# Down-projection of a routed feed-forward layer: token rows as output, W2 as the moving operand, the bias as a broadcast row, and the root of the variance ahead of the scatters

## The chip, the cores and the metric

The kernel runs on one core of one Trainium2 chip. The metric is the time of one execution on the device, in microseconds (us). Three timed runs of the kernel before gave 731.15, 731.3 and 731.71 us; their median is 731.3. One further execution was profiled and took 731.2 us.

A core has five engines with a queue each: TensorE (PE in the profile; its weight loads are listed as PEld), VectorE (DVE), ScalarE (ACT), GpSimd (POOL) and SyncE (SP, which here only issues transfers). PE writes only to PSUM; SBUF is the working memory. Engines wait for each other through semaphores.

## What is computed

One transformer block on 128 sequences of 64 tokens with 128 features: self-attention, strided cross-attention, and a feed-forward layer in which each token uses one of four experts. Each of the three parts ends in a layer norm. The part that matters here is the last one, cut to its core:

```python
gate_logits = jnp.einsum('bld,de->ble', x, Wg) + bg
idx = jnp.argmax(jax.nn.softmax(gate_logits, axis=-1), axis=-1)
h = jnp.einsum('bld,edf->belf', x, W1) + b1[None, :, None, :]
h = jax.nn.gelu(h, approximate=False)
y = jnp.einsum('belf,efd->beld', h, W2) + b2[None, :, None, :]
out = jnp.einsum('beld,ble->bld', y, one_hot(idx, 4))
x = _layernorm(x + out, axis=-1)
```

Everything is float32; a token has 128 features, the hidden layer 512.

## The kernel before, in words

The program has three stretches. A short setup loads constants and weights. Then 64 tiles of 128 tokens go through both attentions in a software pipeline (`steps`), at whose end each token row is scattered, with its token number, to a region of its expert in DRAM (`routed_rows`). Then the feed-forward layer runs over 19 blocks of 512 rows (`BLOCKS`), each of which belongs to one expert; `block_steps` is its pipeline over blocks, with three stages: in step j, block `x_ = j` is loaded and transposed, block `h_ = j - 1` is multiplied, block `z_ = j - 2` is finished.

The order on every engine is written out by hand: each engine runs its own list of instructions, and `after(engine, semaphore, n)` makes it wait until the producer of tile n has counted up.

What one block does before the change:

- SP loads the 512 rows (`xr`, L354) and the expert's packed weights W1, W2, b1, b2 (`wr`, L347).
- PE transposes the rows into a PSUM bank (L567), DVE copies them to `xrT` (L944).
- PE computes the hidden layer in four chunks of 128 features (L541, `hidden`), W1 stationary and the 512 tokens moving; ACT applies gelu with b1 as a per-partition bias (L676) into `gl`.
- PE computes the down-projection (L545, `down`): W2 chunk stationary, `gl` chunk moving, four products accumulated into one bank. Its output has features on partitions and the 512 tokens along the free axis.
- DVE adds b2 per partition and moves this to SBUF as `yT` (L923); PE transposes it back to token rows in a further bank (L558); DVE adds the residual rows (L927, `rr`), takes the statistics (L930, L935), adds epsilon (L938, `ve`) and converts the token numbers (L940, `ids`).
- POOL takes the root (L1046, a power of -0.5), DVE normalises (L948, `on`), and POOL scatters the rows to their places in `out` with four indirect DMAs (L1051). In POOL's queue the order for a block is root, wait for `on`, four scatters; then the root of the next block.

In the setup, SP issues the loads of constants one after the other, ending with the small bias columns (L302, L303), ten pad loads (L307 to L314) and then the first input tiles. PE folds small weights (L377 to L382) and waits for pads and the first tile before its first step (L394). DVE scales a bias (L698) and copies the folded weights. POOL fills some columns (L964, L969) and waits.

The order of the block on POOL is the only thing that a sentence says badly:

```python
after(pool, S.ve3_done, z_)
after(pool, S.on_done, z_ - 2)
tt(rstd3[k % 2][:], ve3[k % 2][:], K.half[:, 0:BK], ALU.pow).then_inc(S.rstd3_done, 1)
carry(pool, cst_loaded)
after(pool, S.on_done, z_)
after(pool, S.ids_done, z_)
for q in range(BK):
    Q.indirect_dma_start(out, ...)
```

Of the kernel before, what the change touches and what calls it, by code (L numbers as in the profile page):

```python
# [8 lines left out]
F32 = mybir.dt.float32  # L9
BF16 = mybir.dt.bfloat16  # L10
I32 = mybir.dt.int32
ALU = mybir.AluOpType
# [160 lines left out]
def build(nc, x, xT_in, cT_in, consts, wqaT, wqb, wkvaT, wkvb, wsmall, brow, brows, wpack, out):  # L173
# [3 lines left out]
    cT_t = cT_in.rearrange("d (t p) -> t d p", p=P)  # L177

    with ExitStack() as ctx:
# [16 lines left out]
        wqkv = sb("wqkv", [P, QKW + G * DH])  # L196
        bout_b, bo_b, bg_b = sb("bout_b", [P, E]), sb("bo_b", [P, E]), sb("bg_b", [P, EXPERTS])
        bk_c, bq_c, bqs = sb("bk_c", [P, 1]), sb("bq_c", [P, 1]), sb("bqs", [P, 1])
        tri16, ones16 = sb("tri16", [P, P], BF16), sb("ones16", [P, P], BF16)
# [36 lines left out]
        wr = ring("wr", 4, [P, WCOLS])  # L236
        xrT, yT = ring("xrT", 2, [P, BLOCK]), ring("yT", 2, [P, BLOCK])
        gl = ring("gl", 2, [P, FC, BLOCK])
# [17 lines left out]
            pe4 base pj rp ipos id  # L256
            xrT_ps xrT_sb h_ps gelu_done y_ps yT_sb yb_ps res_done st3_done mv3_done ve3_done rstd3_done on_done ids_done
            w_ps w_sb bv_ps bo_done setup_v setup_p sched_v ends_done expert_done sched_done""".split()
        S = namedtuple("Semaphores", names)(*[sem(n) for n in names])
# [32 lines left out]
        def _(sp):  # L292
# [9 lines left out]
            sp.dma_start(bk_c[:], brow[0:1, 0:E].rearrange("o (p c) -> (o p) c", c=1)).then_inc(bcol_loaded, 16)  # L302
            sp.dma_start(bq_c[:], brow[0:1, E:2 * E].rearrange("o (p c) -> (o p) c", c=1)).then_inc(bcol_loaded, 16)  # L303
            qlo, qhi = _C["qkpad"]
            vlo, vhi = _C["vpad"]
# [28 lines left out]


            sp.wait_ge(S.ends_done, 1)
            for e in range(EXPERTS):
# [5 lines left out]
            def load_weights(j, k):  # L343
                if live(j, BLOCKS):
                    expert = sp.value_load(sched_i[0:1, 0, bass.ds(j, 1)], min_val=0, max_val=EXPERTS - 1)
                    after(sp, S.yT_sb, j - 4)
                    sp.dma_start(wr[k % 4][:], wpack[expert]).then_inc(w_loaded[k % 4], 16)  # L347

            def load_rows(j, k, i):
# [19 lines left out]
        def _(pe):  # L369
# [19 lines left out]
            def step(t, k, i):  # L389
# [125 lines left out]
                if live(u):  # L515
# [4 lines left out]
                    m.then_inc(S.pT1, 1)  # L520

            steps(pe, step)

# [9 lines left out]
            def block_step(j, k, i):  # L533
# [8 lines left out]

                def down(fc):
                    after(pe, S.gelu_done, h_ * FC + fc)
                    m = mm([bC, bD][(k - 1) % 2][:], hw_[:, FF + fc * E:FF + (fc + 1) * E], hg[:, fc, :], start=(fc == 0), stop=(fc == FC - 1))  # L545
                    if fc == FC - 1:
                        m.then_inc(S.y_ps, 1)

                if live(h_, BLOCKS):
                    after_dma(pe, w_loaded[(k - 1) % 4], i + (k - 1) // 4)  # L550
                    after(pe, S.xrT_sb, h_)
                    hidden(0)
                    hidden(1)
                if live(z_, BLOCKS):
                    after(pe, S.yT_sb, z_)
                    after(pe, S.res_done, z_ - 1)
                    for q in range(BK):
                        m = tr(bE[:, q * P:(q + 1) * P], yT[k % 2][:, q * P:(q + 1) * P], K.ident)  # L558
                    m.then_inc(S.yb_ps, 1)
                if live(h_, BLOCKS):  # L560
                    hidden(2)
                    hidden(3)
# [6 lines left out]
                if live(h_, BLOCKS):  # L569
                    after(pe, S.yT_sb, h_ - 2)  # L570
                    for fc in range(FC):
                        down(fc)

            block_steps(pe, block_step, 2)


        @block.scalar
        def _(act):
            cp = nc.scalar.copy

            def step(t, k, i):
# [79 lines left out]
                if live(u):  # L661
                    after(act, S.pT1, u)
                    cp(pT1[s % 2][:], ps2[:]).then_inc(S.pTc1, 1)  # L663

            act.wait_ge(pads_loaded, 160)
            act.wait_ge(S.setup_v, 10)
            steps(act, step)

            def block_step(j, k, i):
                h_ = j - 1  # L670
                if live(h_, BLOCKS):
                    after_dma(act, w_loaded[(k - 1) % 4], i + (k - 1) // 4)
# [10 lines left out]
        def _(dve):  # L683
# [12 lines left out]
            V.tensor_copy(base[1][:], K.ebase).then_inc(S.setup_v, 1)  # L696
            dve.wait_ge(bcol_loaded, 32)
            V.tensor_scalar(bqs[:], bq_c[:], SCALE, None, ALU.mult).then_inc(S.setup_v, 1)  # L698
# [257 lines left out]
        def _(pool):  # L956
# [84 lines left out]
            def block_step(j, k, i):  # L1041
                z_ = j - 2
                if live(z_, BLOCKS):
# [6 lines left out]
                    for q in range(BK):  # L1050
                        Q.indirect_dma_start(out, bass.IndirectOffsetOnAxis(ids[(k - 2) % 4][:, q:q + 1], 0), on[(k - 2) % 4][:, q, :], None,  # L1051
                                             bounds_check=TOKENS - 1, oob_is_err=False).then_inc(stored[(k - 2) % 4], 16)

# [47 lines left out]
```

## Time and profile before

| | us |
|---|---|
| median of three runs | 731.3 (731.15 to 731.71) |
| the profiled execution | 731.2 |
| its span, from the first to the last instruction | 729.2 |
| setup, until PE's first step (L394) | 0 to 15.2 |
| attention tiles and routing | 15.2 to 552 |
| feed-forward blocks, until the last scatter is issued | 552 to 720.7 |
| landing of the last scatters and the program's end | 720.7 to 729.2 |
| busy: PE, DVE, ACT, POOL | 664.9 (91%), 576.5 (79%), 522.4 (72%), 460.3 (63%) |

How to read it: a page of the profile gives the busy time of each engine, and the granted clock of TensorE as a share of its full speed. The windows split the same numbers by stretches of time. The timeline lists instructions in order: start, duration, engine, line, operation, output and inputs, how many were merged, and in brackets how long the engine had been idle and what ended it. A duration of a matrix instruction includes its latency; the distance between two starts is what it costs in a row. Times in the tables are counted from the span's start.

### The profile page before, as it was taken

What the parts mean: (1) busy time and instruction counts of PE and PEld (TensorE: products, weight loads), DVE (VectorE), ACT (ScalarE), POOL (GpSimd) and SP (SyncE); (2) the same over time, 40 slices, a digit from 0 to 9 for tenths busy, and PEclk for the clock granted to TensorE, in tenths of its full rate; (3) what the DMA queues carried; (4) which work ended last, traced back from release to release, by engine and by line L of the source; (5) the groups of instructions that cost most, each with busy time, mean ns of one, the idle gap of its engine ahead of it and who ended that gap; (6) DMA issues with size and microseconds to landing.
All of it is one profiled execution on the core that took longest, in us unless ns stands there. A gap on an engine that the chain in (4) does not pass through costs nothing. (4 is left out here: it accounts for less than half of the span.)

```text
span 729.2 us, 20549 instructions
## 1 busy us (share of the span) xinstructions
PE 664.9 (91%) x6116; PEld 540.8 (74%) x6116; DVE 576.5 (79%) x2432; ACT 522.4 (72%) x1870; POOL 460.3 (63%) x821
## 2 busy tenths in 40 slices
PE   2999999999999999999999999999726999999970
PEld 1789999999999999999999999998513444444430
DVE  1589999999999999999999999999731556655550
ACT  0799999999999999999999999999302433333320
POOL 1355667777777777777777677676650465666563
PEclk9999999999999999999999999999956999999995
DMA  5101011111111110110110110120035444444210
GB/s 184 30 28 31 25 35 38 34 39 35 34 36 33 33 40 29 33 40 29 33 39 29 36 36 29 39 70 8 17 98 164 132 131 121 142 119 135 63 36 11
DMA packets 41228, 41.46 MB, mean 57 GB/s; under 512 B 7181, under 2 KB 32820, under 8 KB 41056
## 3 DMA queue, kind: packets, MB, share of 16 engines
q1 hardware_dynamic: 36704, 32.40, 15.0%
q0 software_dynamic: 4480, 8.53, 3.5%
q8 instruction: 20, 0.33, 0.2%
q14 instruction: 24, 0.20, 0.1%
HBM read 30.49 MB, written 11.20 MB: 57 GB/s over the span
## 5 line engine op out<-in xcount | busy, mean ns | idle before, releaser
L676 ACT ACTIVATE gl<-ps,wr 128x512 f32<-128x512 f32 x76 | 52.1, 687 | 93.4 <-PE ps L541 92.4
L1051 POOL DMA_INDIRECT out<-on,ids x76 | 74.9, 986 | 56.6 <-issue 53.6
L1011 POOL DMA_INDIRECT routed_rows<-x,ipos x64 | 67.7, 1058 | 56.2 <-POOL x L1008 54.0
L541 PE MATMUL ps<-xrT,wr 128*128 128x512 f32 x152 | 74.1, 612 | 0.9 <-DVE xrT L944 0.9
L545 PE MATMUL ps<-gl,wr 128*128 128x512 f32 x152 | 68.4, 593 | 0.0
L632 ACT ACTIVATE pr<-ps,nmx 128x64 f32<-128x64 f32 x256 | 61.2, 348 | 1.4 <-DVE nmx L757 1.4
L650 ACT ACTIVATE pr<-ps,nmx 128x64 f32<-128x64 f32 x256 | 59.8, 324 | 0.0
L985 POOL TENSOR_TENSOR qkp<-rc,rs 64x160 f32<-64x160 f32 x64 | 33.0, 516 | 34.1 <-DVE rs L725 34.1
L1033 POOL TENSOR_TENSOR rstd<-ve,cst 128x1 f32<-128x1 f32 x64 | 36.9, 577 | 27.5 <-DVE ve L853 27.5
L948 DVE TENSOR_SCALAR on<-rr,mv,rstd 128x128 f32<-128x128 f32 x76 | 21.2, 343 | 37.5 <-POOL rstd L1046 37.5
L541 PEld LDWEIGHTS ps<-xrT,wr 128*128 128x128 f32 x152 | 28.4, 197 | 30.2 <-issue 28.3
L545 PEld LDWEIGHTS ps<-gl,wr 128*128 128x128 f32 x152 | 27.5, 190 | 27.7 <-issue 27.7
L607 ACT COPY vb<-ps 64x16 f32<-64x16 f32 x256 | 42.5, 166 | 5.3 <-DVE rs L725 1.5
L1001 POOL TENSOR_TENSOR prodT<-QK 128x128 f32<-128x128 f32 x64 | 30.4, 475 | 24.3 <-ACT QK L615 23.5
L1023 POOL TENSOR_TENSOR rstd<-ve,cst 128x1 f32<-128x1 f32 x64 | 36.7, 573 | 13.4 <-DVE ve L810 13.4
L802 DVE TENSOR_REDUCE nmx<-ps 128x8 f32<-128x512 f32 x64 | 42.2, 660 | 2.5 <-PE ps L449 2.5
L832 DVE TENSOR_TENSOR sm<-ps,nmx 128x512 f32<-128x512 f32 x64 | 43.5, 680 | 0.0
L663 ACT COPY pT<-ps 128x512 f32<-128x512 f32 x64 | 37.6, 587 | 7.8 <-PE ps L519 3.6
L1028 POOL TENSOR_TENSOR kfm<-kf,cst 128x256 f32<-128x256 f32 x64 | 38.8, 606 | 5.5 <-DVE kf L814 5.5
L465 PE MATMUL ps<-pT,vb 128*32 128x64 f32 x2048 | 41.9, 222 | 0.0
L757 DVE TENSOR_REDUCE nmx<-ps 128x8 f32<-128x512 f32 x64 | 40.1, 627 | 2.0 <-PE ps L415 1.9
L659 ACT ACTIVATE pr<-sm 128x512 f32<-128x512 f32 x64 | 40.9, 638 | 0.3 <-DVE sm L832 0.3
(172 smaller groups left out, 2394.7 us busy)
## 6 DMA issues: line engine op xcount, KB each, us to landing
wr<-wpack SPq DMA_DIRECT2D x19, 514.5 KB, 3.5
xr<-routed_rows SPq DMA_DIRECT2D x19, 264.0 KB, 2.8
xT<-xT_in SPq DMA_DIRECT2D x64, 64.0 KB, 1.9
x_in<-x SPq DMA_DIRECT2D x64, 64.0 KB, 1.8
cT<-cT_in SPq DMA_DIRECT2D x64, 64.0 KB
routed_rows<-padrows SPq DMA_DIRECT2D x7, 264.0 KB, 2.3
out<-on,ids POOLq DMA_INDIRECT x76
cst<-consts SPq DMA_DIRECT2D x1, 1129.0 KB, 5.3
```

Source lines behind the costliest of these rows:

```text
L465: m = mm(ps6[SLOT * z:SLOT * (z + 1), (2 * half + bb) * SEQ:(2 * half + bb + 1) * SEQ], vb[s % 4][:, SLOT * (2 * bb + gp):SLOT * (2 * bb + ...
L541: mm(hid[fc][:], hw_[:, fc * P:(fc + 1) * P], xrT[(k - 1) % 2][:], start=True, stop=True).then_inc(S.h_ps, 1)
L545: m = mm([bC, bD][(k - 1) % 2][:], hw_[:, FF + fc * E:FF + (fc + 1) * E], hg[:, fc, :], start=(fc == 0), stop=(fc == FC - 1))
L607: m = cp(vb[s % 4][64 * g2:64 * g2 + 64, bb * 64:(bb + 1) * 64] .rearrange("p (gp z) -> p gp z", gp=2)[:, :, g2 * 16:g2 * 16 + DH], ps1[64 ...
L632: m = nc.scalar.activation(pr1[s % 2][:, h * SEQ:(h + 1) * SEQ], ps0[:, h * SEQ:(h + 1) * SEQ], ACT.Exp, bias=nmx1[s % 4][:, h:h + 1])
L650: m = nc.scalar.activation(pr1[s % 2][:, h * SEQ:(h + 1) * SEQ], ps0[:, h * SEQ:(h + 1) * SEQ], ACT.Exp, bias=nmx1[s % 4][:, h:h + 1])
L659: nc.scalar.activation(pr0[s % 2][:], sm0[s % 2][:], ACT.Exp).then_inc(S.exp0, 1)
L676: nc.scalar.activation(gl[(k - 1) % 2][:, fc, :], hid[fc][:], ACT.Gelu, bias=wr[(k - 1) % 4][:, FF + FC * E + fc:FF + FC * E + fc + 1]).th ...
L802: V.tensor_reduce(nmx0[s % 4][:], ps1[:].rearrange("p (h k) -> p h k", k=SEQ), AX.X, ALU.max, negate=True).then_inc(S.max0, 1)
L832: tt(sm0[s % 2][:].rearrange("p (h k) -> p h k", k=SEQ), ps1[:].rearrange("p (h k) -> p h k", k=SEQ), nmx0[s % 4][:].unsqueeze(2).broadcas ...
L1011: Q.indirect_dma_start(xs, bass.IndirectOffsetOnAxis(ipos[s // 4 % 2][:, (s % 4):(s % 4) + 1], 0), x2[s % 8][:], None, bounds_check=DUMMY ...
L1051: Q.indirect_dma_start(out, bass.IndirectOffsetOnAxis(ids[(k - 2) % 4][:, q:q + 1], 0), on[(k - 2) % 4][:, q, :], None, bounds_check=TOKEN ...
```

## The change

- **The down-projection** is turned round: the `gl` chunk of 128 tokens is stationary and the W2 chunk of 128 x 128 is the moving operand, so that the output comes out as token rows. Per block there are 16 products of 128 columns in place of four of 512. The transposes of `yT`, the tile `yT` and its bank go away.
- **The bias** b2 now lies along the free axis. DVE adds it to the residual rows ahead of the product (`xrb`, into `rr`), from a tile `b2b` that SP loads for each block with every partition getting the same row; DVE then adds the product from PSUM.
- **The bias rows** do not exist in DRAM as rows that can be picked by expert together with the packed columns, so the setup makes them: SP loads the four b2 columns (`b2_c`), POOL multiplies the identity by each (`b2_d`), PE multiplies by ones, ACT copies the result (`b2_r`) and writes it to DRAM (`b2_rows`) on its own queue. PE's first step waits for that copy.
- **POOL's order**: the root of a block now stands ahead of the scatters of the block before it. For the last two blocks the old order is kept.
- Waits are adapted: SP loads weights after `y_ps` and `xrb` of four blocks before, PE and ACT wait for two loads per block.

The diff, cut to its core:

```diff
         def _(sp):
+            sp.dma_start(b2_c[:], wpack[:, :, WCOLS - FC - 1:WCOLS].rearrange("e p c -> p e c")).then_inc(bcol_loaded, 16)
...
+            sp.wait_ge(lat_loaded, 80)
             sp.wait_ge(S.ends_done, 1)
...
-                    after(sp, S.yT_sb, j - 4)
+                    after(sp, S.y_ps, j - 4)
+                    after(sp, S.xrb, j - 4)
                     sp.dma_start(wr[k % 4][:], wpack[expert]).then_inc(w_loaded[k % 4], 16)
+                    sp.dma_start(b2b[k % 4][:], b2_rows[bass.ds(expert, 1), :].broadcast_to([P, E])).then_inc(w_loaded[k % 4], 16)
...
         def _(pe):
+            pe.wait_ge(S.setup_p, 5)
+            mm(ps7[:], K.ones, b2_d[:], start=True, stop=True).then_inc(S.bv_ps, 1)
+            pe.wait_ge(S.b2_sb, 1)
             steps(pe, step)
...
-                def down(fc):
-                    after(pe, S.gelu_done, h_ * FC + fc)
-                    m = mm([bC, bD][(k - 1) % 2][:], hw_[:, FF + fc * E:FF + (fc + 1) * E], hg[:, fc, :], start=(fc == 0), stop=(fc == FC - 1))
-                    if fc == FC - 1:
+                def down(q):
+                    for fc in range(FC):
+                        if q == 0:
+                            after(pe, S.gelu_done, h_ * FC + fc)
+                        m = mm([bC, bD][(k - 1) % 2][:, q * E:(q + 1) * E], hg[:, fc, q * P:(q + 1) * P], hw_[:, FF + fc * E:FF + (fc + 1) * E],
+                               start=(fc == 0), stop=(fc == FC - 1))
+                    if q == BK - 1:
                         m.then_inc(S.y_ps, 1)
...
-                if live(z_, BLOCKS):
-                    after(pe, S.yT_sb, z_)
-                    after(pe, S.res_done, z_ - 1)
-                    for q in range(BK):
-                        m = tr(bE[:, q * P:(q + 1) * P], yT[k % 2][:, q * P:(q + 1) * P], K.ident)
-                    m.then_inc(S.yb_ps, 1)
...
-                    after(pe, S.yT_sb, h_ - 2)
-                    for fc in range(FC):
-                        down(fc)
+                    after(pe, S.res_done, h_ - 2)
+                    for q in range(BK):
+                        down(q)
...
         def _(act):
+            act.wait_ge(S.bv_ps, 2)
+            nc.scalar.copy(b2_r[:], ps7[0:1, :]).then_inc(S.b2_sb, 1)
+            act.wait_ge(S.b2_sb, 1)
+            act.dma_start(b2_rows.rearrange("(o e) d -> o (e d)", o=1), b2_r[:]).then_inc(lat_loaded, 16)
...
         def _(dve):
-            dve.wait_ge(bcol_loaded, 32)
+            dve.wait_ge(bcol_loaded, 48)
...
+                    xrow = xr[(k - 2) % 4]
+                    after_dma(dve, w_loaded[(k - 2) % 4], 2 * (i + (k - 2) // 4) + 1)
+                    tt(rr[k % 2][:], xrow[:, :, 0:E], b2b[(k - 2) % 4][:].unsqueeze(1).broadcast_to([P, BK, E]), ALU.add).then_inc(S.xrb, 1)
                     after(dve, S.y_ps, z_)
-                    after(dve, S.yb_ps, z_ - 2)
-                    V.tensor_scalar(yT[k % 2][:], [bC, bD][k % 2][:], wr[(k - 2) % 4][:, WCOLS - 1:WCOLS], None, ALU.add).then_inc(S.yT_sb, 1)
-                if live(z_, BLOCKS):
-                    xrow = xr[(k - 2) % 4]
-                    after(dve, S.yb_ps, z_)
-                    tt(rr[k % 2][:], bE[:].rearrange("p (q d) -> p q d", q=BK), xrow[:, :, 0:E], ALU.add).then_inc(S.res_done, 1)
+                    after(dve, S.xrb, z_)
+                    tt(rr[k % 2][:], [bC, bD][k % 2][:].rearrange("p (q d) -> p q d", q=BK), rr[k % 2][:], ALU.add).then_inc(S.res_done, 1)
...
         def _(pool):
+            pool.wait_ge(bcol_loaded, 48)
+            for e in range(EXPERTS):
+                m = tt(b2_d[:, e, :], K.ident, b2_c[:, e, FC:FC + 1].broadcast_to([P, E]), ALU.mult)
+            m.then_inc(S.setup_p, 1)
...
                 if live(z_, BLOCKS):
+                    after(pool, S.on_done, z_ - 1)
+                    after(pool, S.ids_done, z_ - 1)
                     after(pool, S.ve3_done, z_)
-                    after(pool, S.on_done, z_ - 2)
                     tt(rstd3[k % 2][:], ve3[k % 2][:], K.half[:, 0:BK], ALU.pow).then_inc(S.rstd3_done, 1)
-                    carry(pool, cst_loaded)
-                    after(pool, S.on_done, z_)
-                    after(pool, S.ids_done, z_)
...
+                if live(z_ - 1, BLOCKS - 2):
+                    scatter(z_ - 1, k - 3)
+                if isinstance(z_, int) and z_ >= BLOCKS - 2:
+                    scatter(z_, k - 2)
```

(`scatter` holds the waits for `on` and `ids` of its block and the four indirect DMAs.)

## Rows read from the trace of the kernel before

**Rows 1.** The page's head: the span.

```profile
span 729.2 us, 20549 instructions
```

**Rows 2.** Windows: stretch, busy us (count) by engine, granted clock, DMA, GB/s.

```profile
550.00:560.00 10.00, 7.04 (x12) 3.31 (x13) 0.69 (x1) 3.01 (x4) 0.00 (x0) 0.53 0.84 266
...
580.00:600.00 20.00, 20.00 (x66) 10.10 (x65) 12.22 (x47) 8.24 (x12) 13.21 (x14) 1.00 0.48 142
```

**Rows 3.** Timeline, PE, first feed-forward blocks: start, duration, what, idle before.

```profile
560.69 3.60 PE L545 MATMUL ps<-gl,wr 128*128 128x512 f32 x8
...
568.43 3.60 PE L545 MATMUL ps<-gl,wr 128*128 128x512 f32 x8
...
571.87 1.88 PE L541 MATMUL ps<-xrT,wr 128*128 128x512 f32 x4
```

**Rows 4.** Timeline, POOL and DVE, one late block.

```profile
688.96 1.06 POOL L1046 TENSOR_TENSOR rstd<-ve,cst 128x4 f32<-128x4 f32 x1
...
690.05 1.12 DVE L948 TENSOR_SCALAR on<-rr,mv,rstd 128x128 f32<-128x128 f32 x4 [2.46 <-POOL rstd L1046]
...
692.03 1.04 POOL L1051 DMA_INDIRECT out<-on,ids  x1 [2.01 <-issue]
...
696.90 1.06 POOL L1046 TENSOR_TENSOR rstd<-ve,cst 128x4 f32<-128x4 f32 x1
```

**Rows 5.** Timeline, the last block.

```profile
708.45 0.69 DVE L927 TENSOR_TENSOR rr<-ps,xr 128x512 f32<-128x512 f32 x1 [0.75 <-PE ps L558]
...
710.57 0.17 DVE L938 TENSOR_SCALAR ve<-mv 128x4 f32<-128x4 f32 x1
...
719.71 0.97 POOL L1051 DMA_INDIRECT out<-on,ids  x1 [0.30 <-issue]
```

**Rows 6.** Attention: first and last of five products in a row; one group of loads.

```profile
207.19 0.39 PE L425 MATMUL ps<-x1T,wsm 128*128 128x128 f32 x2
...
208.31 0.27 PE L444 MATMUL ps<-cst,x 128*128 128x128 f32 x1
...
L433 PEld LDWEIGHTS ps<-cT,wsm 128*128 128x128 f32 x128 | 19.4, 192 | 0.0
```

**Rows 7.** Timeline, a steady block: the last gelu beside PE.

```profile
614.47 0.60 PE L567 MATMUL ps<-cst,xr 128*128 128x128 f32 x4
...
614.67 0.69 ACT L676 ACTIVATE gl<-ps,wr 128x512 f32<-128x512 f32 x1 [0.17 <-PE ps L541]
...
614.90 3.60 PE L545 MATMUL ps<-gl,wr 128*128 128x512 f32 x8
```

**Rows 8.** The setup: timeline, and two lines' durations (ns min/median/max).

```profile
9.35 0.50 PEld L382 LDWEIGHTS ps<-wsm 128*128 128x128 f32 x2 [2.35 <-DMA wsm<-wsmall]
...
11.54 0.15 DVE L698 TENSOR_SCALAR bqs<-bq_c 128x1 f32<-128x1 f32 x1 [2.37 <-DMA bq_c<-brow]
...
15.22 0.98 PE L394 MATMUL ps<-wqkv,xT 128*128 128x192 f32 x2 [5.07 <-DMA xT<-xT_in]
...
17.23 0.51 POOL L985 TENSOR_TENSOR qkp<-rc,rs 64x160 f32<-64x160 f32 x1 [7.73 <-DVE rs L725]
...
L985 POOLq MODIFY_POOL_CONFIG  x2: 7/7/7, 9.4 to 9.5; - x2
...
L980 POOL TENSOR_TENSOR xb<-x_in,bout_b x64: 445/452/462, 30.7 to 513.7; 128x128 f32<-128x128 f32 x64
```

**Rows 9.** Timeline, the first hidden layer of the feed-forward stage.

```profile
554.04 6.37 PE L541 MATMUL ps<-xrT,wr 128*128 128x512 f32 x8 [0.88 <-DVE xrT L944]
...
556.17 1.28 ACT L676 ACT_TABLE_LOAD   x1 [20.90 <-PE ps L541]
```

**Rows 10.** Timeline, a scatter and `ve` under it; all 19 `ve` (ns min/median/max).

```profile
575.80 0.97 POOL L1051 DMA_INDIRECT out<-on,ids  x1 [0.30 <-issue]
...
576.34 0.43 DVE L938 TENSOR_SCALAR ve<-mv 128x4 f32<-128x4 f32 x1
...
L938 DVE TENSOR_SCALAR ve<-mv x19: 169/170/429, 568.6 to 710.6; 128x4 f32<-128x4 f32 x19
```

More of the change, by code:

```diff
@@ L177, in build @@
     cT_t = cT_in.rearrange("d (t p) -> t d p", p=P)
+    b2_rows = nc.dram_tensor("b2_rows", [EXPERTS, E], F32).ap()
     with ExitStack() as ctx:
@@ L197, in build @@
         bout_b, bo_b, bg_b = sb("bout_b", [P, E]), sb("bo_b", [P, E]), sb("bg_b", [P, EXPERTS])
+        b2_c, b2_d, b2_r = sb("b2_c", [P, EXPERTS, FC + 1]), sb("b2_d", [P, EXPERTS, E]), sb("b2_r", [1, EXPERTS * E])
         bk_c, bq_c, bqs = sb("bk_c", [P, 1]), sb("bq_c", [P, 1]), sb("bqs", [P, 1])
@@ L236, in build @@
         wr = ring("wr", 4, [P, WCOLS])
-        xrT, yT = ring("xrT", 2, [P, BLOCK]), ring("yT", 2, [P, BLOCK])
+        xrT = ring("xrT", 2, [P, BLOCK])
+        b2b = ring("b2b", 4, [P, E])
         gl = ring("gl", 2, [P, FC, BLOCK])
@@ L256, in build @@
             pe4 base pj rp ipos id
-            xrT_ps xrT_sb h_ps gelu_done y_ps yT_sb yb_ps res_done st3_done mv3_done ve3_done rstd3_done on_done ids_done
-            w_ps w_sb bv_ps bo_done setup_v setup_p sched_v ends_done expert_done sched_done""".split()
+            xrT_ps xrT_sb h_ps gelu_done y_ps xrb res_done st3_done mv3_done ve3_done rstd3_done on_done ids_done
+            b2_sb w_ps w_sb bv_ps bo_done setup_v setup_p sched_v ends_done expert_done sched_done""".split()
         S = namedtuple("Semaphores", names)(*[sem(n) for n in names])
@@ L541, in hidden @@
                     mm(hid[fc][:], hw_[:, fc * P:(fc + 1) * P], xrT[(k - 1) % 2][:], start=True, stop=True).then_inc(S.h_ps, 1)
-                def down(fc):
-                    after(pe, S.gelu_done, h_ * FC + fc)
-                    m = mm([bC, bD][(k - 1) % 2][:], hw_[:, FF + fc * E:FF + (fc + 1) * E], hg[:, fc, :], start=(fc == 0), stop=(fc == FC - 1))
-                    if fc == FC - 1:
+                def down(q):
[5 more added lines that the diff above has]
+                    if q == BK - 1:
                         m.then_inc(S.y_ps, 1)
                 if live(h_, BLOCKS):
-                    after_dma(pe, w_loaded[(k - 1) % 4], i + (k - 1) // 4)
+                    after_dma(pe, w_loaded[(k - 1) % 4], 2 * (i + (k - 1) // 4) + 1)
                     after(pe, S.xrT_sb, h_)
@@ L553, in block_step @@
                     hidden(1)
-                if live(z_, BLOCKS):
-                    after(pe, S.yT_sb, z_)
-                    after(pe, S.res_done, z_ - 1)
-                    for q in range(BK):
-                        m = tr(bE[:, q * P:(q + 1) * P], yT[k % 2][:, q * P:(q + 1) * P], K.ident)
-                    m.then_inc(S.yb_ps, 1)
-                if live(h_, BLOCKS):
                     hidden(2)
@@ L569, in block_step @@
                 if live(h_, BLOCKS):
-                    after(pe, S.yT_sb, h_ - 2)
-                    for fc in range(FC):
-                        down(fc)
-            block_steps(pe, block_step, 2)
+                    after(pe, S.res_done, h_ - 2)
+                    for q in range(BK):
+                        down(q)
+            block_steps(pe, block_step, 1)
         @block.scalar
@@ L671, in block_step @@
                 if live(h_, BLOCKS):
-                    after_dma(act, w_loaded[(k - 1) % 4], i + (k - 1) // 4)
+                    after_dma(act, w_loaded[(k - 1) % 4], 2 * (i + (k - 1) // 4) + 1)
                     after(act, S.y_ps, h_ - 2)
@@ L1042, in block_step, with scatter @@
                 z_ = j - 2
+                def scatter(b, kb):
+                    carry(pool, cst_loaded)
+                    after(pool, S.on_done, b)
+                    after(pool, S.ids_done, b)
+                    for q in range(BK):
+                        Q.indirect_dma_start(out, bass.IndirectOffsetOnAxis(ids[kb % 4][:, q:q + 1], 0), on[kb % 4][:, q, :], None,
+                                             bounds_check=TOKENS - 1, oob_is_err=False).then_inc(stored[kb % 4], 16)
                 if live(z_, BLOCKS):
+                    after(pool, S.on_done, z_ - 1)
+                    after(pool, S.ids_done, z_ - 1)
                     after(pool, S.ve3_done, z_)
-                    after(pool, S.on_done, z_ - 2)
                     tt(rstd3[k % 2][:], ve3[k % 2][:], K.half[:, 0:BK], ALU.pow).then_inc(S.rstd3_done, 1)
-                    carry(pool, cst_loaded)
-                    after(pool, S.on_done, z_)
-                    after(pool, S.ids_done, z_)
-                    for q in range(BK):
-                        Q.indirect_dma_start(out, bass.IndirectOffsetOnAxis(ids[(k - 2) % 4][:, q:q + 1], 0), on[(k - 2) % 4][:, q, :], None,
-                                             bounds_check=TOKENS - 1, oob_is_err=False).then_inc(stored[(k - 2) % 4], 16)
+                if live(z_ - 1, BLOCKS - 2):
+                    scatter(z_ - 1, k - 3)
+                if isinstance(z_, int) and z_ >= BLOCKS - 2:
+                    scatter(z_, k - 2)
             block_steps(pool, block_step, 2)
```

## The prediction, made before the change was run

> **What bounds the kernel now.** I read the page's head first: the span is 729.2 us [rows 1], and the profiled execution took 731.2, 2.0 more; the runs' median is 731.3, so a sum made against this execution is carried over with 0.1 added. Then the windows by stage: from 580 to 600 us, in the feed-forward stage, PE is busy for 20.00 of 20 us, at a granted clock of 1.00 [rows 2]. The timeline of PE says what one block costs there: the down-projection begins at 560.69 and again at 568.43, 7.74 later, and its eight instructions of 512 columns take 568.43 to 571.87, 0.43 each [rows 3]. Eight such for the hidden layer and eight for the down-projection make 6.88; the other 0.86 are eight transposes at 0.108.
>
> The second clock is POOL. Late in the stage its root begins at 688.96 and at 696.90, 7.94 apart: 1.06 of root, 1.12 in which DVE normalises while POOL waits, 0.86 until the first scatter starts, then four scatters in 4.85 [rows 4]. That is 0.2 a block more than PE needs, so POOL falls behind, and over the last half of the 19 blocks DVE sits in `on` waiting for the root, and PE waits for DVE. The chain of the end is POOL's alone: the last scatter starts at 719.71 and ends at 720.68 [rows 5]; the 8.5 us from there to the span's end are the landing and the closing of the program, which the change leaves alone. The attention stages before 530 us are not edited, so what happens ahead of them shifts them as a whole.
>
> **PE's block.** Four transposes of yT leave: 4 x 0.108 = 0.43 gained. The four products of 512 columns become sixteen of 128, and each float32 product is two instructions here, so eight become 32, each with its own weight load. The columns streamed are the same; the question is whether 32 loads hide. The nearest rows are the attention stage's chain of five full 128x128x128 float32 products (L425 to L439): ten instructions, ten different weights, 207.19 to 208.31, 0.112 each, although one load shows 192 ns [rows 6]. So the loads overlap, and the down-projection costs 32 x 0.112 = 3.58 in place of 3.44. The block becomes 3.44 + 0.43 + 3.58 = 7.45. Bounds: 0.107 (512 columns in 0.43, divided by four) gives 7.30, and 0.192 per load, nothing hidden, gives 10.0; I take 0.112, which is the same operation.
>
> The first group of the new order needs all four gelu outputs within 0.67 us. In the steady stage the hidden layer ends and the transposes start at 614.47, the last gelu runs 614.67 to 615.36, and the down-projection starts at 614.90 [rows 7]: the fourth chunk's first instruction would come at 615.57 and its load at 615.46, 0.1 after the gelu. Bounds 0 to 0.1 a block; I take 0.03. Nothing else is queued in front: the wait for `res_done` two blocks back is long met, and xrT is copied about 4.7 us into a block of 7.45.
>
> **POOL, DVE, SP.** With the root ahead of the previous block's scatters, POOL no longer waits for `on`: 1.06 + 0.3 to 0.9 (a scatter's gap behind another, [rows 5], or behind a wait, [rows 4]) + 4.85 = 6.2 to 6.8 a block, under 7.45. DVE loses the yT pass and gains one add of rows and bias, both 512 columns (0.7), now ahead of the product instead of behind it; its work is 0.7 of add, 2.3 from the first pass to `ve` [rows 5], 0.7 of xrT and 1.1 of `on` [rows 4], about 5 us a block. If the add were not covered, it would cost its 0.7 a block again. SP gets one more load (the bias row, 64 KB) per block, behind the weight load; both are due two blocks later, and the loads of rows queued behind are due a block and a half later: nothing. The new waits of SP, PE and ACT on `xrb`, `y_ps` and two loads are met in the same way.
>
> **The end.** Without a shift from the start, the first down-projection still begins at 560.69 and ends at 564.27; 17 blocks of 7.45 bring the last block to 691.0 and its product, with a wait for the last gelu of 0.2, to 698.3. From the first pass of DVE to `ve` it takes 708.45 to 710.74 [rows 5], so the last root could start at 700.8. It cannot: for the last two blocks both scatter groups stand ahead of it. The root before it starts at 693.5 and ends at 694.6; eight scatters follow to about 704.9 to 705.4. Then root 1.06, `on` 1.15, 0.86, four scatters 4.85: 712.8 to 713.3, against 720.68. With the gelu wait of 0.03 x 17 the stage gives -7.4, and 4.5 us of the possible gain stay behind the doubled scatters.
>
> **The start.** Here the change adds a serial chain. Behind bq_c, SP issues b2_c, 512 pieces of 20 B. The five small loads ahead of it, 128 pieces each, take from the arrival of wsm (9.35) to that of bq_c (11.54) [rows 8], 2.2 us or 3.4 ns a piece; 512 pieces are 1.8 us, so b2_c lands at about 13.3. POOL waits for it, then makes four products of 128x128 (0.45 each, 1.8; L980) [rows 8]. The row MODIFY_POOL_CONFIG at 9.4 to 9.5 stands ahead of the first tensor operation in the trace, and that one runs at 17.23 [rows 8]; nothing shows POOL able to run one sooner. So the first product starts between 13.3 and 17.2; with no row nearer to either end I take the middle, 15.3. The Trainium skill (GPSIMD Engine Reference, Instruction dispatch) prices the first call after such a load at about 6 us, by which it would be 15.5 and the sum 0.2 higher; no run here shows it. At 17.2 PE multiplies by ones, two instructions of 512 columns at the lower clock level (1.2 GHz; the first feed-forward window shows a granted 0.53 [rows 2]): the first such pair starts at 554.04 and releases ACT at 556.17, 2.13 later [rows 9]. ACT loads its table, 1.28 [rows 9], in front of its copy (a 128x512 pass is 0.69 [rows 7]), and all of PE's program waits behind that copy. 17.2 + 2.1 + 1.3 + 0.7 = 21.3; PE's first step began at 15.22 [rows 8]. So +6.1. Low bound: POOL starts at 13.3, but PE first needs the pads, which queue behind b2_c and ahead of the x tile that released PE at 15.22: no earlier than about 15.5, +4.4. High bound: POOL at 17.2, +8.0. DVE's wait for b2_c delays bqs and wqkv, met before 15; ACT's write of the bias rows delays no step.
>
> **Sum.** 729.2 - 7.4 + 6.1 = 727.9 of span, 729.9 with the 2.0 outside, 730.0 by the median.
>
> **Rivals.** (a) The start costs less: with POOL not held by its code, +4.4 to +5, 728.5. For it: the configuring ends 7.7 us before the first use shown. Against: nothing between shows POOL ready.
> (b) Slower: DVE and POOL hold each other up. So far `on` always ran while POOL waited; now it runs beside scatters. The trace has one such meeting: `ve`, usually 0.17, took 0.43 from 576.34 and ended with the scatter of 575.80 at 576.77 [rows 10]. If POOL pays the whole 1.12 of `on` and the 0.7 of the bias add, its block is 8.0 to 8.6; it decides from 7.6, where 17 blocks eat the gain. At 8.0 the result is about 9 us more, 739. Against: the median of the 19 `ve` is 0.170 [rows 10], although most of them ran beside or just ahead of a scatter. The Trainium skill (SBUF — State Buffer, on the shared port pair) calls this an exclusive lock for a whole instruction; the row of 0.43 agrees with it.
> (c) Weight loads bind. An instruction at 0.156 instead of 0.112, a little under the 0.192 that one load shows [rows 6], gives 8.85 a block and 19 x 1.4 = 27 us in all, 757. The Trainium skill (TensorE: Matmul & The Clock Gate, Back-to-back issue gap) has such a stretch: 81 ns a product at 128 columns against 56 for products alone; that ratio gives the 0.156, and the rows of the attention chain disagree with it. A smaller form is the gelu wait at 0.2 a block: +3, 733.
> (d) The reorder does not do what it says: POOL is not what holds the last blocks back. Then only PE's part remains; since the new block is 7.45 either way, the time stays 730, and only the reading changes.
> Besides, the rises of the clock at the start and in the first feed-forward block may come a microsecond earlier or later against the work; a microsecond at half the clock does half the work, so together they move the total by up to 1 either way.
>
> **How the numbers follow.** Differences under 0.2% (1.5 us) are about what a measurement of this kernel cannot tell from none. Forecast 0.53 (own range 728.5 to 732; 0.20 of it faster, 0.31 within, 0.02 slower), (a) 0.23, all faster, (b) 0.11 and (c) 0.13 with its small form, slower; (d) is inside the forecast. Faster 0.43, within 0.31, slower 0.26. The range runs from the low start-up bound with a lucky clock, 727.0, to the small form of (c) and the weak form of (b), 735.0.
>
> **What would show it.** After: PE's block 7.45 with no gap, 32 instructions of the down-projection 0.112 apart; POOL's root following `ve` at once and POOL idle 0.6 to 1.2 a block; two scatter groups ahead of the last root; PE's first step at 21.3, with POOL's first product at 15.3. Wrong if the first step comes before 19 or after 23, if POOL's period stays above 7.6, or if the down-projection is over 3.8.

## The result, and the profile after

The changed kernel takes 726.62 us by the median of four runs (725.72 to 727.4) against 731.22 for the kernel before (730.99 to 731.71). The ratio is 0.9933, with an interval of 0.9921 to 0.9944. The forecast was 730.0 and the range began at 727.0, so the kernel came out 0.4 us below the range. The profiled execution, one of the slower two of the four, took 727.4 with a span of 725.6, against 731.2 and 729.2 before [rows 1].

The page of the changed kernel, its head and one of its costliest groups (busy us, mean ns of one, idle time before):

```profile
span 725.6 us, 21386 instructions
## 1 busy us (share of the span) xinstructions
PE 662.5 (91%) x6498; PEld 576.3 (79%) x6498; DVE 574.6 (79%) x2432; ACT 523.3 (72%) x1871; POOL 461.7 (64%) x825
...
L558 PEld LDWEIGHTS ps<-wr,gl 128*128 128x128 f32 x608 | 69.5, 192 | 0.8 <-issue 0.5
```

**The start.** The timeline of the changed kernel's setup (start, duration, engine, line, operation, output and inputs, count, idle time before and what ended it; `b_c`, `b_d` and `b_r` are `b2_c`, `b2_d` and `b2_r`):

```profile
0.71 1.28 ACT L673 ACT_TABLE_LOAD   x1 [0.71 <-PEq L1114]
...
11.47 0.15 DVE L709 TENSOR_SCALAR bqs<-bq_c 128x1 f32<-128x1 f32 x1 [2.35 <-DMA b_c<-wpack]
11.59 1.46 POOL L984 TENSOR_TENSOR b_d<-cst,b_c 128x128 f32<-128x128 f32 x4 [2.14 <-DMA b_c<-wpack]
...
15.41 2.05 PE L531 MATMUL ps<-b_d,cst 128*128 128x512 f32 x2 [5.51 <-DMA w<-consts]
...
17.49 0.57 ACT L673 COPY b_r<-ps 1x512 f32<-1x512 f32 x1 [15.49 <-PE ps L531]
...
18.12 1.01 PE L402 MATMUL ps<-wqkv,xT 128*128 128x192 f32 x2 [0.66 <-ACT b_r L673]
```

PE's first step comes at 18.12 in place of 15.22 [rows 8], 2.9 later. The bias columns have landed by 11.47, when bq_c alone was waited for until 11.54 before; POOL multiplies at once; ACT's table load has long been done. PE's product with ones waits for a pad load, the last `w`.

**The feed-forward blocks.** PE's timeline, the first down-projection and two steady blocks:

```profile
565.05 3.74 PE L558 MATMUL ps<-wr,gl 128*128 128x128 f32 x32
...
643.08 3.60 PE L552 MATMUL ps<-xrT,wr 128*128 128x512 f32 x8
646.52 0.60 PE L574 MATMUL ps<-cst,xr 128*128 128x128 f32 x4
646.96 3.74 PE L558 MATMUL ps<-wr,gl 128*128 128x128 f32 x32
650.53 3.60 PE L552 MATMUL ps<-xrT,wr 128*128 128x512 f32 x8
```

A block is 7.45 (643.08 to 650.53), with no idle time in it. The 32 instructions of the down-projection take from 646.96 to 650.53, 3.57 or 0.112 each, although each has a weight load of its own, of 192 ns by the page's group. POOL and DVE over the same block:

```profile
645.66 1.04 POOL L1070 TENSOR_TENSOR rstd<-ve,cst 128x4 f32<-128x4 f32 x1 [1.34 <-DVE ve L948]
...
646.90 1.04 POOL L1063 DMA_INDIRECT out<-on,ids  x1 [0.20 <-issue]
...
647.88 1.14 DVE L958 TENSOR_SCALAR on<-rr,mv,rstd 128x128 f32<-128x128 f32 x4
...
650.80 0.97 POOL L1063 DMA_INDIRECT out<-on,ids  x1 [0.30 <-issue]
...
653.19 1.04 POOL L1070 TENSOR_TENSOR rstd<-ve,cst 128x4 f32<-128x4 f32 x1 [1.41 <-DVE ids L950]
```

The first scatter follows the root without a wait for `on`; POOL's work ends at 651.77, 6.1 after the root began, and POOL then waits 1.4 for the next `ve`. Before, its root followed the scatters without such a wait, and its block was 7.94 [rows 4].

**The tail** on POOL and DVE (before: [rows 5]):

```profile
699.11 1.09 POOL L1063 DMA_INDIRECT out<-on,ids  x1 [0.20 <-issue]
...
704.90 0.41 DVE L948 TENSOR_SCALAR ve<-mv 128x4 f32<-128x4 f32 x1
...
708.15 0.97 POOL L1063 DMA_INDIRECT out<-on,ids  x1 [0.30 <-issue]
709.14 1.05 POOL L1070 TENSOR_TENSOR rstd<-ve,cst 128x4 f32<-128x4 f32 x1
710.23 1.11 DVE L958 TENSOR_SCALAR on<-rr,mv,rstd 128x128 f32<-128x128 f32 x4 [4.91 <-POOL rstd L1070]
712.20 1.03 POOL L1063 DMA_INDIRECT out<-on,ids  x1 [2.00 <-issue]
...
716.08 0.97 POOL L1063 DMA_INDIRECT out<-on,ids  x1 [0.30 <-issue]
```

The last `ve` is there at 705.3, and its root starts at 709.14, behind two groups of scatters, as the new order has it.

**The sum of the two spans.** PE's first step: +2.90. From there to the first down-projection: 546.93 against 545.47, +1.46, in instructions of the engines that the change did not touch. From the first down-projection to the end of the last scatter: 565.05 to 717.05, 152.0, against 560.69 to 720.68, 160.0, so -8.0. Together -3.6, and the spans differ by that.

### The profile page after: what moved, and what is told of

It is laid out like the page before. It is cut to its first block and busy times, and to the rows that moved or that the text cites. A ratio compares the mean times of both kernels' runs of the same rounds, so it can differ in the third digit from the quotient of the medians.

```text
span 725.6 us, 21386 instructions
## 1 busy us (share of the span) xinstructions
PE 662.5 (91%) x6498; PEld 576.3 (79%) x6498; DVE 574.6 (79%) x2432; ACT 523.3 (72%) x1871; POOL 461.7 (64%) x825
## 5 line engine op out<-in xcount | busy, mean ns | idle before, releaser
L552 PE MATMUL ps<-xrT,wr 128*128 128x512 f32 x152 | 71.0, 611 | 0.9 <-DVE xrT L954 0.9
L558 PE MATMUL ps<-wr,gl 128*128 128x128 f32 x608 | 71.3, 275 | 0.1
L558 PEld LDWEIGHTS ps<-wr,gl 128*128 128x128 f32 x608 | 69.5, 192 | 0.8 <-issue 0.5
L1070 POOL TENSOR_TENSOR rstd<-ve,cst 128x4 f32<-128x4 f32 x19 | 19.8, 1040 | 47.9 <-DVE ve L948 25.2
L954 DVE COPY xrT<-ps 128x512 f32<-128x512 f32 x19 | 13.1, 691 | 45.3 <-PE ps L574 45.3
```

The source lines that it names most:

```text
L552: mm(hid[fc][:], hw_[:, fc * P:(fc + 1) * P], xrT[(k - 1) % 2][:], start=True, stop=True).then_inc(S.h_ps, 1)
L558: m = mm([bC, bD][(k - 1) % 2][:, q * E:(q + 1) * E], hg[:, fc, q * P:(q + 1) * P], hw_[:, FF + fc * E:FF + (fc + 1) * E], start=(fc == 0) ...
```

## The experiments

Each kernel was run beside the kernel before on the same chip. Its ratio is to those runs, so ratios of different experiments can be set side by side. What was held against the runs is called theory S, C, T, W, F or L in the expectations.

**The bias rows given.** The whole chain at the start is removed: the rows of b2 come in as an input.

```diff
-    b2_rows = nc.dram_tensor("b2_rows", [EXPERTS, E], F32).ap()
...
-            pool.wait_ge(bcol_loaded, 48)
-            for e in range(EXPERTS):
-                m = tt(b2_d[:, e, :], K.ident, b2_c[:, e, FC:FC + 1].broadcast_to([P, E]), ALU.mult)
...
-            pe.wait_ge(S.setup_p, 5)
-            mm(ps7[:], K.ones, b2_d[:], start=True, stop=True).then_inc(S.bv_ps, 1)
-            pe.wait_ge(S.b2_sb, 1)
...
+        "b2_rows": a["L0_ffn_b2"],
```

> The bias rows come in as an input of their own, so the chain that makes them at the start is gone (column load, four POOL products, PE's product with ones, ACT's copy, the write) and nothing else. The prediction's terms: the chain holds PE for 6.1 us (4.4 to 8.0), so 726.6 - 6.1 = 720.5, and ACT's table load of 1.28 was part of it. Theory S, from the trace of the changed kernel: PE's first step stood at 18.12 against 15.22, so the chain is worth 2.9 and no more; PE's first step returns to 15.2 and the time to 723.7. Theory C: the changed kernel lost a further 0.92 between 519 and 526 us, where TensorE's granted clock fell to the lower level earlier against the work; if that comes with the delay of the start, it goes with it, the shift to the first down-projection goes from 4.36 to 0, and the time is 722.3.

Measured: 723.88 (722.49 to 724.81), ratio 0.9894 (0.9879 to 0.9909). Its timeline at the start:

```profile
15.08 0.98 PE L397 MATMUL ps<-wqkv,xT 128*128 128x192 f32 x2 [5.24 <-DMA xT<-xT_in]
...
17.02 1.28 ACT L606 ACT_TABLE_LOAD   x1 [17.02 <-DVE rs L724]
```

Against 0.9933 the difference is 0.39% or 2.9 us, and PE's first step is back: theory S. The prediction's 6.1 would have given 0.985. Theory C's 722.3 would have given 0.9878, just outside the interval, so the times alone hardly exclude it. The profiled execution, 722.49, fits it better than the other three do; the profiles compared below (the 1.46 us between) take theory C away.

**PE's product earlier.** The chain stays, but PE multiplies by ones before it waits for the pads.

```diff
+            pe.wait_ge(S.setup_p, 5)
+            mm(ps7[:], K.ones, b2_d[:], start=True, stop=True).then_inc(S.bv_ps, 1)
+            pe.wait_ge(S.b2_sb, 1)
             pe.wait_ge(pads_loaded, 160)
...
-            pe.wait_ge(S.setup_p, 5)
-            mm(ps7[:], K.ones, b2_d[:], start=True, stop=True).then_inc(S.bv_ps, 1)
-            pe.wait_ge(S.b2_sb, 1)
             steps(pe, step)
```

> The changed kernel with PE's product with ones moved ahead of PE's wait for the pads; nothing else. Theory F (the pads are the floor of the start): POOL's four products end at 13.05, so PE's product runs from 13.2 to 15.2 under the pads' loads, ACT's copy ends near 15.9, and PE's first step comes at 16.0 in place of 18.1; the chain then costs 0.8 in place of 2.9 and the median falls by 2.1, to 724.5. Rival, the prediction's order of causes: the bias columns and POOL's first product are what the chain waits for; then the place of the product changes nothing and PE's first step stays at 18.1, the time at 726.6.

Measured: 724.01 (723.91 to 724.05), ratio 0.9897 (0.9878 to 0.9916). The timeline:

```profile
11.76 1.46 POOL L984 TENSOR_TENSOR b_d<-cst,b_c 128x128 f32<-128x128 f32 x4 [2.22 <-DMA b_c<-wpack]
...
13.37 2.04 PE L396 MATMUL ps<-b_d,cst 128*128 128x512 f32 x2 [3.40 <-POOL b_d L984]
...
16.08 1.01 PE L405 MATMUL ps<-wqkv,xT 128*128 128x192 f32 x2 [0.66 <-ACT b_r L673]
```

PE's product now follows POOL's at 13.37, and the first step stands at 16.08, as theory F has it. In the changed kernel the chain waited for the pads, and neither for the bias columns nor for POOL. Theory F's 724.5 is a ratio of 0.9908, inside the interval; the rival's 726.6, or 0.9937, is outside it.

**The table load behind a wait.** ACT's waits for the setup are put between its wait for PE's product and the copy.

```diff
             act.wait_ge(S.bv_ps, 2)
+            act.wait_ge(pads_loaded, 160)
+            act.wait_ge(S.setup_v, 10)
             nc.scalar.copy(b2_r[:], ps7[0:1, :]).then_inc(S.b2_sb, 1)
             act.wait_ge(S.b2_sb, 1)
             act.dma_start(b2_rows.rearrange("(o e) d -> o (e d)", o=1), b2_r[:]).then_inc(lat_loaded, 16)
-            act.wait_ge(pads_loaded, 160)
-            act.wait_ge(S.setup_v, 10)
```

> The changed kernel with ACT's two waits for the setup moved from behind the copy of the bias rows to between its wait for PE's product and the copy, so that a wait stands by itself ahead of the copy. Theory L (the table load goes in front of the instruction that needs it, behind waits that stand by themselves and ahead of the one that the instruction carries): the load of 1.28 now runs behind PE's product, and PE's first step comes at 19.4 in place of 18.1, the time is about 728; this is the placement that the prediction priced. Rival (the load runs when ACT's program begins, wherever its waits stand): it stays at 0.7, PE's first step at 18.1, the time unchanged at 725.7 to 727.4.

Measured, one execution: 725.98. The timeline:

```profile
15.31 1.28 ACT L675 ACT_TABLE_LOAD   x1 [15.31 <-DMA w<-consts]
...
15.49 2.05 PE L531 MATMUL ps<-b_d,cst 128*128 128x512 f32 x2 [5.13 <-DMA w<-consts]
17.58 0.57 ACT L675 COPY b_r<-ps 1x512 f32<-1x512 f32 x1 [0.98 <-PE ps L531]
...
18.20 1.01 PE L402 MATMUL ps<-wqkv,xT 128*128 128x192 f32 x2 [0.66 <-ACT b_r L675]
```

Both expectations miss. The load did move, from 0.71 to 15.31, so it is not tied to the program's beginning; it ran when the pads were there and ahead of PE's product, so the wait that comes first in the source was not the one that held it. It is hidden in both places, and PE's first step hardly moves (18.20). A load in series with the copy was not produced, so its price there stays untested.

**POOL's order alone**, in the kernel before, with its old down-projection.

```diff
                 if live(z_, BLOCKS):
+                    after(pool, S.on_done, z_ - 1)
+                    after(pool, S.ids_done, z_ - 1)
                     after(pool, S.ve3_done, z_)
-                    after(pool, S.on_done, z_ - 2)
                     tt(rstd3[k % 2][:], ve3[k % 2][:], K.half[:, 0:BK], ALU.pow).then_inc(S.rstd3_done, 1)
...
+                if live(z_ - 1, BLOCKS - 2):
+                    scatter(z_ - 1, k - 3)
+                if isinstance(z_, int) and z_ >= BLOCKS - 2:
+                    scatter(z_, k - 2)
```

> The kernel before with POOL's new order alone (root ahead of the scatters of the block before); the down-projection and the bias as before. Theory T (two clocks): PE's block of 7.74 now binds in place of POOL's 7.94, the last root still stands behind two scatter groups, and the last scatter ends at about 719.6 in place of 720.7: 1.1 us faster, 730.1. Rival (the order carries the gain): most of the 8.0 us that the feed-forward stage lost in the changed kernel come from here, 724 to 726. The prediction's rival (d), that the order does nothing: 731.2, with POOL's period still 7.9.

Measured: 730.81 (729.73 to 732.05) against 731.78, ratio 0.9983 (0.9974 to 0.9992). The last scatter ends at 719.95. PE's timeline:

```profile
653.78 3.60 PE L545 MATMUL ps<-gl,wr 128*128 128x512 f32 x8
...
661.53 3.60 PE L545 MATMUL ps<-gl,wr 128*128 128x512 f32 x8
```

A block is 7.75: POOL is out of the way and PE's old work, with four transposes more, is the bound. Theory T.

**The down-projection alone**: the changed kernel with POOL's old order, the edit above taken back.

> The changed kernel with POOL's old order (root and scatters of the same block together); the down-projection with rows as output, the bias rows and the chain at the start as in the changed kernel. Theory T: POOL's block of 7.94 binds from the first blocks on although PE needs 7.45; the last scatter ends some 4 us later than in the kernel before, by the delay of the start, less 0.5 for the shorter way to the first root: 734 to 735. Rival (PE's shorter block carries the gain): the stage loses 5 us or more and the time is 729 or less.

Measured: 732.87 (732.4 to 734.5), ratio 1.0018 (1.0009 to 1.0027). POOL's timeline:

```profile
658.51 1.06 POOL L1060 TENSOR_TENSOR rstd<-ve,cst 128x4 f32<-128x4 f32 x1
661.58 1.04 POOL L1065 DMA_INDIRECT out<-on,ids  x1 [2.01 <-issue]
...
666.45 1.07 POOL L1060 TENSOR_TENSOR rstd<-ve,cst 128x4 f32<-128x4 f32 x1
```

The old 7.94 is back, with the wait of 2.01 for `on`. The sign is that of theory T and, by the ratio, the loss is some 1.5 to 2.5 us smaller than it said: the stage from the first down-projection to the last scatter's end is 1.4 shorter than in the kernel before, where 0.5 was expected. The first root now comes 6.15 after the first down-projection (564.02 to 570.17) and not 8.17.

One part alone gives -0.17%, the other +0.18%; both together -0.67%. The +0.18% has in it the delay of the start, 2.9 us or 0.4%, which the order alone does not have. So the fair comparison is that of the stage by itself: 160.0 before, 159.1 with the order alone (560.84 to 719.95), 158.6 with the down-projection alone (564.02 to 722.61), 152.0 with both. Each part removes one of two bounds that lie 0.2 us a block apart.

**The last root ahead of block 17's scatters.**

```diff
-                if live(z_ - 1, BLOCKS - 2):
+                if live(z_ - 1, BLOCKS):
                     scatter(z_ - 1, k - 3)
-                if isinstance(z_, int) and z_ >= BLOCKS - 2:
+                if isinstance(z_, int) and z_ == BLOCKS - 1:
                     scatter(z_, k - 2)
```

> The changed kernel with the last root moved ahead of the scatters of block 17, so that it stands behind one group of scatters and not behind two. The prediction's text: 4.5 us of the gain stay behind the doubled scatters, so up to 4.5 come back, 722.1. Theory W (POOL's work): from the root of block 17 on POOL has two roots and twelve scatters to do whichever order they stand in; the order saves only the 2.0 in which POOL waited for the last on, less the wait for the last ve (scatters of block 16 end at 704.0, ve at 705.3) and a gap: 0.5 to 0.7, 726.0.

Measured: 726.21 (725.6 to 726.7), ratio 0.9921 (0.9907 to 0.9934), which the times cannot tell from the changed kernel. The trace can: from the first down-projection (564.41) to the end of the last scatter (714.88 + 0.97) it is 151.4, 0.6 less. POOL's timeline:

```profile
702.43 0.97 POOL L1063 DMA_INDIRECT out<-on,ids  x1 [0.30 <-issue]
704.61 1.04 POOL L1070 TENSOR_TENSOR rstd<-ve,cst 128x4 f32<-128x4 f32 x1 [1.21 <-DVE ids L950]
...
714.88 0.97 POOL L1063 DMA_INDIRECT out<-on,ids  x1 [0.30 <-issue]
```

The root comes 3.9 earlier against its block (704.61 for 709.14, of which 0.6 is the earlier first down-projection), and nearly all of that is spent on the group of scatters that it overtook: theory W.

**One scatter ahead, three behind.** `scatter` gets a list of its four parts.

```diff
-                if live(z_ - 1, BLOCKS - 2):
-                    scatter(z_ - 1, k - 3)
-                if isinstance(z_, int) and z_ >= BLOCKS - 2:
+                if live(z_ - 1, BLOCKS):
+                    scatter(z_ - 1, k - 3, range(1, BK) if isinstance(z_, int) and z_ == BLOCKS - 1 else range(BK))
+                if isinstance(z_, int) and z_ == BLOCKS - 2:
+                    scatter(z_, k - 2, range(1))
+                if isinstance(z_, int) and z_ == BLOCKS - 1:
                     scatter(z_, k - 2)
```

> The changed kernel with one scatter of block 17 ahead of the last root and three behind it, so that POOL neither waits for the last ve nor for the last on. Theory W (POOL's work sets the end): the root starts as soon as the last ve is there, 705.4 at the start of the changed kernel's profile, then seven scatters at 1.27; from the first down-projection to the end of the last scatter 150.2, against 152.0 in the changed kernel and 151.4 with the whole group behind the root; the median falls by 1.8 to 724.8. The prediction's text (4.5 us stay behind the doubled scatters): 147.5.

Measured: 725.25 (724.42 to 726.35), ratio 0.9917 (0.9894 to 0.9939), which again the times cannot tell from the changed kernel; in the trace 150.4 (564.11 to 714.52), 1.6 less than the changed kernel. POOL's timeline:

```profile
703.41 0.97 POOL L1063 DMA_INDIRECT out<-on,ids  x1 [0.30 <-issue]
704.56 1.04 POOL L1070 TENSOR_TENSOR rstd<-ve,cst 128x4 f32<-128x4 f32 x1 [0.17 <-DVE ids L950]
...
713.55 0.97 POOL L1063 DMA_INDIRECT out<-on,ids  x1 [0.30 <-issue]
```

POOL waits 0.17 and not 1.21 or 2.0; from the last but one root on (696.92) its longest gap is 0.30.

**Both improvements together**: the rows given, and the split.

> The bias rows as an input of their own and the split of block 17's scatters, together. If both act in different places they add up: 723.9 - 1.8 = 722.1 by the median, 0.9 to 1.2% faster than the kernel before. If the end of the last scatter is not what ends the run: 723.9.

Measured: 722.43 (722.17 to 723.36), ratio 0.9877 (0.9856 to 0.9898). It is the fastest version by its median; the intervals of this ratio and of the one with the rows given overlap. The two gains add up: 0.9894 less the 0.0016 that the split gained on the changed kernel is 0.9878. From the first down-projection to the last scatter's end it is again 150.4.

**The 1.46 us between.** No kernel was made for this; the ten profiles narrow it down. From PE's first step to the first down-projection the engines run the same instructions in all ten, ACT's first table load and SP's loads of the bias rows aside, and it takes 545.5 us before, 546.9 in the changed kernel, and 545.0 (rows given), 545.5 (product earlier), 545.4 (table load), 545.4 (order alone), 545.7 (down-projection alone), 546.5 (last root), 545.7 (split) and 546.3 (both). So the profile of the changed kernel is the longest in a spread of 1.9.

Of the 1.46, 0.30 is there at the last projection of an attention tile (495.08 - 18.12 against 491.88 - 15.22), 0.91 more at the last scatter of attention (550.15 against 546.04), and 0.25 more at the first down-projection. What happens in the middle part, windows show (stretch, busy us and count of PE, PEld, DVE, ACT, POOL, granted clock, DMA share, GB/s). The changed kernel, where attention drains:

```profile
519.20:523.20 4.00, 2.79 (x18) 1.99 (x16) 3.21 (x18) 1.11 (x6) 3.10 (x7) 0.94 0.06 21
523.20:527.20 4.00, 3.56 (x15) 2.97 (x15) 2.83 (x15) 1.78 (x7) 1.45 (x4) 0.50 0.00 0
```

and the kernel with the down-projection alone, whose last projection of a tile starts at the same 495.08:

```profile
519.20:523.20 4.00, 2.70 (x19) 1.95 (x16) 3.21 (x18) 1.10 (x7) 3.10 (x7) 1.00 0.06 21
523.20:527.20 4.00, 3.02 (x23) 2.34 (x23) 3.65 (x21) 1.71 (x7) 1.84 (x5) 1.00 0.00 0
```

The same work stands in the same place, and the granted clock falls from the upper to the lower level (2.4 to 1.2 GHz) at about 523 in the one and after 527 in the other; 15 instructions of PE fit into the four microseconds instead of 23. With a start at 18.3 and a length of 545.7, this second kernel also shows that the loss does not come with the delay of the start, and so do the table load behind a wait (18.2 and 545.4) and the split (18.4 and 545.7): theory C falls.

The fall is not all of it. With the rows given, the clock is down about as early against PE's first step (a mean of 0.61 in 519.20 to 523.20), and yet the stretch is the shortest, 545.0. There the clock is up again well before the first down-projection at 560.08 (0.54 in 554 to 558, 1.00 in 558 to 562); in the changed kernel it rises later against its first down-projection at 565.05 (0.50 in 558 to 562, 0.79 in 562 to 566). Worked out from these shares, as an estimate, the rise comes 2.4 us before the down-projection in the one and 1.4 in the other. What sets the fall and the rise in one execution or another stays open.

## Why the prediction missed

The forecast for the profiled execution was 727.9 of span and 2.0 outside; it had 725.6 and 1.8. Of the 2.3 in the span, the start gives -3.2, the feed-forward stage -0.6, and the stretch between, forecast as unchanged, +1.46. It was luck that this last part hid 1.46 of a miss of 3.8 in the other two.

- **The start, +6.1 forecast, +2.9 measured: the step that failed.** Its sum was 17.2 + 2.1 + 1.3 + 0.7 = 21.3. In the changed kernel it is 15.41 + 2.08 + 0 + 0.63 = 18.12. Two terms are at fault. First, PE's product was placed behind POOL's at 17.2, with POOL's first product at 15.3 by the middle between two bounds; it ran at 11.59, below the lower bound of 13.3, because the 512 small pieces cost little and POOL was free. Issued at 6.7, they took 4.8 us to land, as bq_c did from 6.2: they came about 0.5 behind it, where 1.8 was forecast, and bq_c itself landed some 0.5 earlier than in the kernel before, where it took 5.2 from 6.3. Second, "ACT loads its table, 1.28, in front of its copy" priced in series what ran at 0.71. That the load stood behind the wait in [rows 9] was a fact of that place, and the prediction gave it no bound from below: the low bound of +4.4 is 15.5 + 2.1 + 1.3 + 0.7 and so has the 1.28 in it. Without it that bound is 3.1, just above the 2.9 measured, and the range, which began at 727.0, begins at 725.7 with the measured time inside. (By its own terms, 730.0 less 1.7 for the low start and 1 for the clock, the range began at 727.3 and not at 727.0; that changes nothing here.)
- **The floor that the low bound named was the right one.** "PE first needs the pads, no earlier than about 15.5": 15.41, and moving the product ahead of that wait gave back 2.0 of the 2.9.
- **Rival (a)** had the cause, POOL not held, and the price wrong for the same reason: 728.5.
- **POOL's first product.** In the trace the configuring stands at 9.4 and the first product runs at 11.59, released by the load; each of the four takes 392 ns. The Trainium skill (GPSIMD Engine Reference, Instruction dispatch) prices a first call after newly loaded code at about 6 us; by that, as an estimate, the first product would have come at 15.4. The trace shows no such wait: the product came 2.2 after the configuring. Whether it belongs to newly loaded code no run shows. The rows of that line (minimum, median and maximum in ns; first to last start):

```profile
L984 POOL TENSOR_TENSOR b_d<-cst,b_c x4: 392/392/394, 11.6 to 12.7; 128x128 f32<-128x128 f32 x4
L984 POOLq MODIFY_POOL_CONFIG  x2: 6/6/6, 9.4 to 9.4; - x2
```

- **PE's block**: 7.45 forecast, 7.45 measured; 0.112 an instruction forecast and measured. Rival (c) falls: 32 loads of 192 ns each leave the products 0.112 apart, without idle time. The gelu wait of 0.03 a block is not there.
- **POOL's block**: 6.2 to 6.8 forecast, 6.1 measured, and 1.4 idle where 0.6 to 1.2 was forecast. Rival (b) falls: beside the scatters one `on` of 128 columns takes 357 ns in the mean (median 340, the longest 589) where it took 343 alone, 0.06 a block. The new bias add, which reads two tiles of SBUF beside the scatters, is not held up:

```profile
L934 DVE TENSOR_TENSOR rr<-xr,b2b x19: 678/682/687, 565.9 to 700.0; 128x512 f32<-128x512 f32 x19
```

  The Trainium skill (SBUF — State Buffer, on the shared port pair) speaks of an exclusive lock, held for the whole instruction, between GpSimd and certain VectorE instructions, among them one with two inputs in SBUF when the GpSimd one reads SBUF. `ve` at 0.41 in the tail, with a scatter beside it, agrees with a lock; the bias adds, with two such inputs, show none beside these scatters.
- **Rival (d)** falls. With the new down-projection and the old order the time is 732.87, and the order is worth 0.85% there. The prediction's "since the new block is 7.45 either way, the time stays 730" left out that PE waits when POOL is behind: in that kernel the down-projections are 7.45 apart at 645.92 and 653.37, but 7.93 apart at 684.92 and 692.85, and POOL's 7.94 is there from the second root on.
- **The tail**: the stage came out at -8.0 for -7.4. The last scatter ended where the early end of the prediction's span has it (712.8 without the shift; 717.05 - 4.36 = 712.7), from which the prediction had taken 0.5 for a gelu wait that is not there. "4.5 us of the possible gain stay behind the doubled scatters" was wrong: a root that waits behind scatters costs only what POOL later idles. Moved, it gave 0.6, and 1.6 with the split.
- **The clock**, "up to 1 either way": the spread over ten profiles is 1.9, and the changed kernel's own profile lay 1.46 from that of the kernel before.

## What to carry to other kernels

When two engines have nearly the same period, neither edit alone pays much (here 0.9 and 1.4 us of the stage, against 8.0 for both); read both periods from starts in the timeline and price the edits as a pair. In a serial chain, follow which wait ends last at each link, and give every term a bound from below, also a fixed cost such as a table load: most of this miss was two terms that ran beside something else, the table load of 1.28 and POOL's products, which ended 2.4 before PE could start. An instruction that waits in a busy engine's queue costs only the idle time that it causes later, so count that engine's remaining work before pricing the wait.

## What the runs showed of the hardware that was not expected

- ACT's first table load ran at 0.71, 15.31 or 17.02, in kernels that differ in the waits and the instruction behind it, and in none of the three did PE's first step wait for it. Which wait holds it was not found.
- A load of 512 pieces of 20 B landed about 0.5 us behind the load of 128 pieces issued in front of it (both 4.8 us after their issue, at 6.7 and 6.2).
- The same stretch of instructions differed by up to 1.9 us over ten profiles, and where they were compared TensorE's clock fell and rose at other points of the work. Differences below that cannot be read from the span of single profiles, though stages between two points of the trace can (152.0 to 152.1 from the first down-projection to the last scatter's end in the four kernels with the tail of the change, 150.4 in both with the split).
